# Transformer block with routed experts: row maxima of the attention scores handled in two halves per batch, with values and roundings moved to ScalarE

### What does this kernel compute?

```python
B, L, D, HEADS, DHEAD = 4, 256, 256, 16, 16           # experts: 8, top 2, hidden 512
mod = (silu(c) @ Wmod).reshape(4, 6, 1, 256)
sa, ca, ga, sb, cb, gb = (mod[:, i] for i in range(6)) # |ga|, |gb| raised to at least 0.25
h = layernorm(x) * (1 + ca) + sa
q, k, v = h @ Wq + bq, h @ Wk + bk, h @ Wv + bv        # in 16 heads of 16
a = softmax(einsum('blhd,bLhd->bhlL', q, k) / 16)
attn = einsum('bhlL,bLhd->blhd', a, v) @ Wo + bo
x = x + ga * attn
h = layernorm(x) * (1 + cb) + sb
logits = h @ gate; weights, experts = top_k(logits, 2); weights = softmax(weights)
moe = sum over the two experts e of weight_e * ((silu(h @ w0[e]) * (h @ w1[e])) @ wo[e])
out = x + gb * moe
```

### What was edited?

- The maxima of a batch are taken in two halves of four steps `g` each: `score` goes through the first four head pairs for both query tiles, then the last four. Each half is transposed, negated, split and moved into `qs` by its own DMAs. `mx` and `mneg` are laid out for it.
- The first half of batch b+1 is handled at step 4 of batch b, the second at its end. `score_T` waits for the first half at step 0 and for the second at step 4.
- `weighted(b, 3)`, the copy of its result and the routing ranks and places move behind the first `score_T` of the next batch.
- ScalarE copies the values out of PSUM, without their bias. That bias, times Wo, is added once to the output bias: two more matmuls ahead of the projections of batch 1, and one VectorE addition. For batches 2 and 3 ScalarE writes also the rounded part of h.
- VectorE's remainders of batch 1's q and k go into its sequence of batch 0's row maxima.
- On SyncE's queue the loads of experts 0 and 1 come before the third stack, one load of an expert comes between the two halves, and for batch 1 the four broadcasts of the gates come between the two halves.

The hunks that only declare a buffer or semaphores (`bv_b` to `bv_c`, `mx`, `bias_ps`, `bias_ok`, `hhi_ok`, `m_in`) are left out in part.

```diff
@@ -109,7 +109,7 @@
         rstd = sb("rstd", [P, 2, T], F32)
         mhalf = sb("mhalf", [P, QT], F32)
         euler = sb("euler", [P, QT], F32)
-        mx = sb("mx", [P, 2, QT, HEADS], F32)
+        mx = sb("mx", [P, 2, 2, QT, NG], F32)
         attn_at = top[0]
         whi = sb("whi", [P, 4, KC, D], F32R)
         wlo = sb("wlo", [P, 4, KC, D], F32R)
@@ -123,7 +123,7 @@
         olo = at("olo", [P, KC, L], F32R, top[0])
         hlo = sb("hlo", [P, KC, L], F32R)
         qk = sb("qk", [P, 4, KC, L], F32R)
-        mneg = sb("mneg", [HEADS, 2, L], F32R)
+        mneg = sb("mneg", [NG, 2, L], F32R)
         stack_end = top[0]
         oT = at("oT", [P, HEADS // 4, L], F32, late + 16384)
         on = at("on", [P, QT, D], F32, late + 20480)
@@ -320,9 +323,9 @@
         x2_out = sem("x2_out")
         out_done = sem("out_done")
 
-        def landed(b):
-
-            return 64 * (b // 2 + 1)
+        def landed(b, half):
+
+            return 64 * (2 * b + half + 1)
 
         def stack_rows(engine, b, hp):
@@ -385,7 +388,8 @@
                     sp.dma_start(bqk[:, i, m:m + 1],
                                  bias.rearrange("(g4 m d) c -> m d c g4", m=2, d=DH)[m],
                                  allow_slow_non_contiguous=True).then_inc(small_in, 16)
-            sp.dma_start(bv_b[:], bv.partition_broadcast(P)).then_inc(small_in, 16)
+            sp.dma_start(bv_c[:], bv.rearrange("(k p) -> p k", p=P),
+                         allow_slow_non_contiguous=True).then_inc(small_in, 16)
             sp.dma_start(bo_b[:], bo.partition_broadcast(P)).then_inc(small_in, 16)
             sp.dma_start(gate_sb[:], rows(gate)).then_inc(small_in, 16)
             for k in range(KC):
@@ -397,15 +401,15 @@
             def stack(b):
                 stack_rows(sp, b, 0)
 
-            def maxima(b):
-
-                p = b % 2
+            def maxima(b, half):
+
+                n = NG // 2
                 for i, ready in enumerate((mhi_ok, mlo_ok)):
-                    sp.wait_ge(ready, b + 1)
+                    sp.wait_ge(ready, 2 * b + half + 1)
                     for hp in range(2):
                         r = HR * hp + RS - 1 + RS * i
-                        sp.dma_start(qs[hp][b % 3][r:r + 1, :, :].bitcast(F32),
-                                     mneg[NG * hp:NG * hp + NG, i, :].bitcast(F32)).then_inc(m_in[p], 16)
+                        sp.dma_start(qs[hp][b % 3][r:r + 1, n * half:n * half + n, :].bitcast(F32),
+                                     mneg[n * hp:n * hp + n, i, :].bitcast(F32)).then_inc(m_in, 16)
 
             def keep_x2(b):
@@ -424,37 +428,42 @@
 
             stack(0)
             stack(1)
-            stack(2)
-            maxima(0)
+            experts(0, 2)
 
             sp.wait_ge(pad_ok, 2)
             sp.dma_start(acc_d[B * L:B * L + P], h2T[:, 0, :]).then_inc(pad_out, 16)
             sp.dma_start(h2_d[B * L:B * L + P], h2T[:].rearrange("p k t -> p (k t)")).then_inc(pad_out, 16)
             sp.dma_start(info_d.rearrange("(r p) c -> r p c", p=P), pad_info[:]).then_inc(pad_out, 16)
+            maxima(0, 0)
+            stack(2)
+            maxima(0, 1)
 
 
             sp.wait_ge(gate_rows, 2)
             for i, (r, c) in ((GA, (32, 0)), (SBI, (32, D)), (CB1, (64, 0)), (GB, (64, D))):
                 sp.dma_start(mod_d[i], mrow[r:r + B, c:c + D]).then_inc(mod_out, 16)
-            sp.wait_ge(mod_out, 64)
-            sp.wait_ge(wsplit_ok, 4)
-            for i in range(4):
-                sp.dma_start(gates[:, i], mod_d[i].partition_broadcast(P)).then_inc(gates_in, 16)
-            sp.wait_ge(gates_in, 64)
             for b in range(B):
                 if b == 1:
                     stack(3)
-                if b >= 2:
-                    sp.wait_ge(t_ps, NG * b)
-                experts(*((0, 2), (2, 1), (3, 2), (5, 3))[b])
-                if b == 1:
                     sp.wait_ge(hT_ps, B)
                     sp.wait_ge(h_ok, B)
                     load_wex(NE - 1, 1)
-                if b and b + 1 < B:
-                    keep_x2(b - 1)
+                elif b:
+                    sp.wait_ge(t_ps, NG * b)
+                    experts(*((3, 1), (5, 3))[b - 2])
                 if b + 1 < B:
-                    maxima(b + 1)
+                    maxima(b + 1, 0)
+                    if b:
+                        keep_x2(b - 1)
+                        experts(2 * b, 1)
+                    else:
+                        sp.wait_ge(mod_out, 64)
+                        sp.wait_ge(wsplit_ok, 4)
+                        for i in range(4):
+                            sp.dma_start(gates[:, i], mod_d[i].partition_broadcast(P)).then_inc(gates_in, 16)
+                    maxima(b + 1, 1)
+                if b == 0:
+                    sp.wait_ge(gates_in, 64)
                 sp.dma_start(h2_d[L * b:L * b + L, D:2 * D].rearrange("(t p) d -> p t d", p=P),
                              gates[:, GB, b, :].unsqueeze(1).broadcast_to([P, QT, D])).then_inc(gb_out, 16)
@@ -557,7 +566,7 @@
             stack(2)
 
             pool.wait_ge(gates_in, 64)
-            pool.wait_ge(small_in, 112)
+            pool.wait_ge(bias_ok, 1)
             for b in range(B):
                 link(nc.gpsimd.tensor_tensor(gbo[:], bo_b[:], gates[:, GA, b, :], ALU.mult))
                 pool.wait_ge(h1n_ok, b + 1)
@@ -662,9 +671,26 @@
                 act.wait_ge(modT_ok, 1)
                 if b:
                     act.wait_ge(h_ok, b)
+                if b >= 2:
+                    act.wait_ge(v_ps, b)
                 for k in range(KC):
+                    if b >= 2:
+                        nc.scalar.activation(hhi[:, k, :], ps_wk[:, k, :], ACT.Identity, scale=modT[:, 2 + k, b:b + 1],
+                                             bias=modT[:, k, b:b + 1]).then_inc(hhi_ok, 1)
                     nc.scalar.activation(hT[:, k, :], ps_wk[:, k, :], ACT.Identity, scale=modT[:, 2 + k, b:b + 1],
                                          bias=modT[:, k, b:b + 1]).then_inc(hT_ok, 1)
+
+            def keep_v(b):
+
+                act.wait_ge(v_ps, b + 1)
+                if b == 0:
+                    act.wait_ge(ones_ok, 1)
+                elif b == B - 1:
+                    act.wait_ge(va_last_ok, 1)
+                for t in range(QT):
+                    last = nc.scalar.activation(values(b)[:, t, :, 0:DH],
+                                                ps_v[:, t, :].rearrange("p (h d) -> p h d", h=HEADS), ACT.Copy)
+                last.then_inc(va_ok, 1)
 
             def keep_qk(b):
@@ -679,11 +705,11 @@
                                                     bias=bqk[:, i, m:m + 1])
                     last.then_inc(ready, 1)
 
-            def maxima(b):
-                act.wait_ge(mT_ps, b + 1)
-                if b:
-                    act.wait_ge(m_in[(b - 1) % 2], landed(b - 1))
-                nc.scalar.activation(mneg[:, 0, :], ps_w[0:HEADS, 0:L], ACT.Copy, scale=-1.0).then_inc(mhi_ok, 1)
+            def maxima(b, half):
+                act.wait_ge(mT_ps, 2 * b + half + 1)
+                if b or half:
+                    act.wait_ge(m_in, landed(b, half) - 64)
+                nc.scalar.activation(mneg[:, 0, :], ps_w[0:NG, 0:L], ACT.Copy, scale=-1.0).then_inc(mhi_ok, 1)
 
             def exponentials(b, g):
                 u = NG * b + g
@@ -736,6 +762,7 @@
             fill_ks(1)
             keep_qk(0)
             modulate(1)
+            keep_v(0)
             act.wait_ge(mod_ps, 2)
             for n in (1, 2):
                 nc.scalar.activation(mrow[32 * n:32 * n + B, :], ps_s[0][32 * n:32 * n + B].rearrange("p a b -> p (a b)"),
@@ -746,30 +773,36 @@
             zero_qs(1, 1)
             keep_qk(1)
             modulate(2)
+            keep_v(1)
             fill_ks(2)
             zero_qs(2, 0)
-            zero_qs(2, 1)
             keep_qk(2)
             modulate(3)
+            keep_v(2)
+            maxima(0, 0)
+            zero_qs(2, 1)
             keep_qk(3)
-            maxima(0)
+            keep_v(3)
+            maxima(0, 1)
             for b in range(B):
                 for g in range(NG):
                     exponentials(b, g)
+                    if b and g == 0:
+                        keep_o(b - 1, 1)
+                    if g == 4 and b + 1 < B:
+                        maxima(b + 1, 0)
                     if b:
                         if g == 2 - (b == B - 1):
                             split_o(b - 1)
                         elif g == 5 + (b == B - 1):
                             keep_h2T(b - 1)
-                        elif g == 7:
-                            if b + 1 < B:
-                                maxima(b + 1)
-                            exp_gap(b - 1)
                     if g == 5:
                         keep_o(b, 0)
-                if b == 0:
-                    maxima(1)
-                keep_o(b, 1)
+                if b + 1 < B:
+                    maxima(b + 1, 1)
+                if b:
```

(118 more changed lines are left out.)

### What does the profiler show before the change?

One profiled execution on the slowest core, in us unless ns is written; L12 is line 12 of the kernel. 1 busy time (PEld: TensorE's weight loads), 2 busy tenths in 40 slices (PEclk: granted clock), 3 DMA queues, 4 the chain that ended last, 5 costly groups with the idle time before them and its releaser, 6 DMA issues.

```text
span 315.2 us, 5032 instructions
## 1 busy us (share of the span) xinstructions
PE 249.7 (79%) x1528; PEld 204.2 (65%) x1528; DVE 203.6 (65%) x454; ACT 152.7 (48%) x215; POOL 130.2 (41%) x136
## 2 busy tenths in 40 slices
PE   6694958796597697787644969999999999999920
PEld 6474857663575475575533757888888888888810
DVE  2786787865167778535768458767777777777300
ACT  6768604352244252546441345475757566666200
POOL 5486120008701221041326254756565747465330
PEclk9998678699597899879655589999999999999995
DMA  6964560278971191189102972253534344444314
GB/s 222 267 176 116 147 177 2 73 266 293 243 178 67 56 250 35 35 230 246 64 2 74 341 255 52 51 94 62 101 55 99 59 96 61 94 66 86 36 19 148
DMA packets 33624, 39.32 MB, mean 125 GB/s; under 512 B 10925, under 2 KB 25725, under 8 KB 33534
## 3 DMA queue, kind: packets, MB, share of 16 engines
q1 hardware_dynamic: 26334, 25.19, 27.9%
q0 software_dynamic: 7200, 13.29, 19.7%
q10 hardware_dynamic: 64, 0.52, 0.4%
HBM read 25.80 MB, written 7.78 MB: 107 GB/s over the span
## 4 chain that ended last, share of the span: by engine, by line
PE 54%; DVE 14%; DMA 13%; issue 6%; SPq 6%; POOL 2%; ACT 2%; POOLq 1%; ACTq 0%; DVEq 0%
PE ps_t L1229 22%; PE ps_s L1521 12%; PE ps_t L1299 5%; PE ps_s L1276 4%; DMA wex<-L_ffn_wo_kernel 3%; DMA qs<-mneg 3%; PE ps_pv L1312 3%; PE ps_pv L1512 3%; DMA w_raw<-L_attn_Wq 2%; DVE mx L908 2%; DMA ks<-qk 2%; PE ps_w L1229 2%; SPq L342 1%; PE ps_s L1484 1%; SPq L407 1%
## 5 line engine op out<-in xcount | busy, mean ns | idle before, releaser
L616 POOL DMA_INDIRECT mixture_sums<-ys,ets x23 | 46.8, 2035 | 46.4 <-DMA mixture_sums<-ys,ets 26.1
L1166 DVE TENSOR_TENSOR elo<-w,ehi 128x1024 fp32r<-128x1024 f32 x46 | 54.4, 1221 | 6.3 <-issue 4.6
L908 DVE TENSOR_REDUCE mx<-ps_s 128x2 f32<-128x512 f32 x64 | 41.3, 684 | 21.5 <-PE ps_s L1276 21.5
L693 ACT ACTIVATE probs<-ps_t 128x1024 f32<-128x1024 f32 x32 | 32.1, 1024 | 39.8 <-PE ps_t L1299 39.8
L789 ACT ACTIVATE ehi<-w 128x1024 fp32r x46 | 46.1, 1053 | 5.1 <-DVE texp_i L1045 4.1
L1521 PE MATMUL ps_s<-wex,iT 128*128 x184 | 43.7, 381 | 3.3 <-DMA wex<-L_ffn_wo_kernel 2.5
L1229 PE MATMUL ps_t<-ehi,xhi 128*128 128x512 f32 x92 | 40.1, 436 | 1.2 <-issue 0.7
L1276 PE MATMUL ps_s<-ks,qs 128*128 128x256 f32 x128 | 28.7, 344 | 13.8 <-DVE mx L908 12.7
L1521 PEld LDWEIGHTS ps_s<-wex,iT 128*128 128x128 f32 x184 | 33.2, 190 | 7.4 <-issue 3.8
L1229 PE MATMUL ps_t<-ehi,xlo 128*128 128x512 f32 x92 | 37.7, 410 | 0.0
L1229 PE MATMUL ps_t<-elo,xhi 128*128 128x512 f32 x92 | 37.4, 406 | 0.0
(11 more groups left out here) (191 smaller groups left out, 438.6 us busy)
## 6 DMA issues: line engine op xcount, KB each, us to landing
w<-L_ffn_w_kernel SPq DMA_DIRECT2D x16, 512.0 KB, 7.1
wex<-L_ffn_wo_kernel SPq DMA_DIRECT2D x8, 512.0 KB, 8.8
gates<-mod_scratch SPq DMA_DIRECT2D x4, 512.0 KB, 5.3
wmod_sb<-L_wmod SPq DMA_DIRECT2D x3, 512.0 KB, 5.3
qs<-qk SPq DMA_DIRECT2D x12, 128.0 KB, 3.2
qs<-qk POOLq DMA_DIRECT2D x12, 128.0 KB, 3.4
ks<-qk POOLq DMA_DIRECT2D x12, 128.0 KB, 4.3
ks<-qk SPq DMA_DIRECT2D x12, 128.0 KB, 4.3
```

What stands on the lines that cost most here:

```text
L616: nc.gpsimd.indirect_dma_start(out=acc_d, out_offset=bass.IndirectOffsetOnAxis(ap=ets[par][:, TOK:TOK + 1], axis=0), in_=ys[par][:], in_of ...
L693: nc.scalar.activation(probs[:, g % 4], ps_t[g % 2][:], ACT.Exp, scale=1.0 / DH).then_inc(exp_ok, 1)
L908: nc.vector.reduce_max(mx[:, b % 2, qt, NG * hp + 2 * gg:NG * hp + 2 * gg + 2], ps_s[hp][:], AX.X).then_inc(mx_ok, 1)
L1166: nc.vector.tensor_tensor(elo[par][:, k, :], w01[:, bass.ds(e, 1), k, :].rearrange("p e f -> p (e f)"), ehi[par][:, k, :].bitcast(F32), AL ...
```

### How long did it take before?

| | before |
|---|---|
| median of 3 runs | 315.69 us (315.2 to 320.29) |
| profiled execution: its own time / its span | 317.0 us / 315.2 us |
| TensorE matmul busy | 249.7 us (79%) |
| VectorE busy | 203.6 us (65%) |
| ScalarE busy | 152.7 us (48%) |
| GpSimd busy | 130.2 us (41%) |
| mean granted TensorE clock | 0.867 |

### What did the forecast say?

Attention was taken as bound by TensorE and, at batch boundaries, the row maxima's round trip; 4 + 8 + 4 + 1 = 17 us, less 3, left 14 us: 301.5 us predicted, 8 times in 10 between 295 and 309.

### Did it help?

Run time went up by 3.1%.

The changed kernel took 326.05 us (median of 4, 325.57 to 328.5) against 317.32 us for the kernel before beside it: ratio 1.0314, 95% interval 1.0209 to 1.0418. It is slower by 3%.

The account below looks back on a forecast made before the run.

Parts of the forecast that it names:

- took off 3 us: Deduction from the 17 us sum, for added shared PSUM buffer uses at step 4 and expert and gate loads before second halves.
- gaps of 4.7, 9.9 and 4.6 us: TensorE said to stand before batch 0, between batches 0 and 1, and between 1 and 2, around the row maxima's round trip.
- sketch of a slower kernel: Second halves queue behind loads, stalling TensorE at step 4 by up to 7.41 us; ScalarE delays exponentials: 318 us; slower 0.03.
- First boundary: Gap before batch 0's transposed scores, 53.29 to 57.97: 4 us of 4.7 expected back.
- Second boundary: Gap between batches 0 and 1, 72.60 to 82.54, with 7.41 us of maxima DMA: 8 us of 9.9 expected back.
- Later boundaries: Batches 1 to 2 and 2 to 3: 2 us back each, as reductions keep VectorE near its limit and expert choice stays.
- ScalarE's taking of values and roundings: In batch 0's scores: frees VectorE, 1 us net after the bias matmuls.
- what attention saves reaches the end: After attention: the 14 us left should reach the kernel's end, since the experts wait for attention's end.

### Why was the prediction wrong?

**Main cause of the measured outcome.** The change takes away the waits of the transposed scores for the row maxima (7.6 us before, none after), but two reorderings that came with it make two waits that are longer in sum. The third stack of queries and keys (batch 2's), issued late on SyncE and held by a zeroing that ScalarE does late, keeps ScalarE from taking batch 3's q and k until 52.96 us; TensorE waits 6.2 us and then has the half clock for 15 us. The broadcasts of the gates, issued at 76.2 in place of 62.6 us, shift GpSimd's in-order list by 13.5 us, so that the reciprocal root of batch 0's second norm comes 6.4 us after its input, and TensorE waits 7.3 us. With the third stack alone put back the ratio to the kernel before fell from 1.0314 to 1.0011 (320.2 us); with the gates alone put back to 1.0112 (318.3 us); with both put back to 0.982 and, in a second run, 0.9894 (0.9832 to 0.9957, 312.2 us). The rest of the change is thus a gain of 1 to 2%, and the reorderings cost 4 to 5%. Only 2.7 of the 8.9 us by which the changed kernel's span is longer stand at the last transposed score; the others come behind attention, where TensorE waits for the experts' last weights (last paragraphs of this section).

**The failed step: the prediction let the first half of the maxima travel early and priced what stood ahead of the second halves, but not what the reordering left behind them.** It took off 3 us for more uses of a shared buffer and for loads ahead of the second halves, and put what slips back at nothing. With both halves of batch 1 behind 2 MB of gates no transposed score waited for its maxima, and the shared buffer made the transposes of the maxima wait 1.7 us once, in batch 0's scores, and 0.4 us or less at a time after it. The cost lay in the work that was moved back on the queues of SyncE, ScalarE and GpSimd: a stack whose landing frees a buffer (6.2 us of wait), and gates whose landing starts a list of GpSimd (7.3 us).

**The prediction also misread the gaps: it priced them as if TensorE stood still in them.** The gaps of 4.7, 9.9 and 4.6 us lie between two entries of a chain of waits, and TensorE did other work in them. In the kernel before (each window with its length and the busy time of PE, PEld, DVE, ACT, POOL, granted clock, DMA share, GB/s):

```profile
53.29:57.97 4.68, 1.47 (x9) 0.86 (x8) 4.39 (x10) 1.66 (x2) 0.00 (x0) 0.89 0.11 31
72.60:82.54 9.94, 3.11 (x28) 1.88 (x28) 3.58 (x7) 0.97 (x2) 8.30 (x13) 0.74 0.90 287
103.91:108.54 4.63, 2.21 (x26) 1.20 (x26) 4.09 (x24) 1.17 (x3) 0.35 (x1) 0.96 0.03 6
```

Of the first gap 3.2 us were idle, of the second 6.8, of the third 2.4. The forecast took back 4, 8 and 2 us, of the first two more than there was to take.

**The sketch of a slower kernel (second halves behind the loads stall TensorE at step 4, 318 us) missed too.** The trace after has no such wait; ScalarE's long wait, 8.85 us, was for the third stack's landing, not for the landing of a half.

**First boundary: 4 us were forecast, and 1.2 us came** (the first transposed score at 56.8 for 58.0). The halves did what they were for: from the last transpose of batch 0's maxima to the first transposed score it took 0.7 us in place of 5.0. But that transpose came 3.1 us later than before, behind the wait of 6.2 us. And even with both orders put back, where the first transposed score came at 50.1 (53.5 in the other execution), the second half of batch 1's maxima was transposed 21.0 us after that of batch 0, where the kernel before took 19.3 us. VectorE had not been idle in the gap of 4.7 us: it did four row maxima in it (54.72 to 57.27) and began to raise the gates' magnitudes to their bound at 57.31. Without the gap TensorE waits for the same work, 2.81 us in one piece in the kernel with both orders put back and the loads of experts 0 and 1 moved late. Intervals from one batch's last transpose of maxima to the next batch's, in us, worked out from the traces:

| | batch 0 | batch 1 | batch 2 |
|---|---|---|---|
| before | 19.3 | 32.1 | 26.6 |
| changed | 21.3 | 30.5 | 26.2 |
| third stack alone put back | 20.9 | 31.8 | 27.2 |
| gates alone put back | 20.4 | 25.9 | 27.3 |
| both put back, first run | 20.7 | 24.8 | 26.9 |
| both put back, second run | 21.0 | 25.9 | 27.3 |
| both put back, loads late | 19.4 | 26.0 | 27.3 |

**Second boundary: 8 us were forecast.** The mechanism was right, the size was not: the gap of 9.9 us, in which TensorE was idle for 6.8, is gone in the changed kernel. The late gates took most of it back (batch 1 took 30.5 us for 32.1); with the gates alone put back the interval is 6.2 us shorter than before, and with both orders put back as well (7.3 in the other execution).

**Later boundaries: 2 us each were forecast, and next to nothing came.** Batch 2's interval is 26.2 us changed and 26.9 to 27.3 with both orders put back, for 26.6 before. TensorE's wait for `h2r` in it is 2.1 us in place of 1.2; the diff puts its norm one row maximum later in VectorE's order. From the last transpose of batch 3's maxima to the last transposed score it took 16.1 us before, 15.8 changed, and 14.7 with both orders put back (second run), the last with a granted clock of 1.00 in place of 0.89; whether the halves have a part in it isn't shown.

**That ScalarE's taking of values and roundings gives 1 us net** was not tried by itself. With both orders put back the last transpose of batch 0's maxima came at 49.3 and 52.8 us in two executions, and at 53.0 before; so far apart, they don't tell.

**That what attention saves reaches the end** held for part of it. With both orders put back attention's last transposed score came 9.0 us sooner, the kernel's end 5.0. From the start of the experts' first down projection to the end of the span it took 130.6 us and 127.3 before. TensorE had waited 4.7 us for the experts' last weights (2.5 before) and made the first eight down matmuls in 3.77 us, at the lower clock, for 1.99. In the changed kernel this wait is 9.9 us: TensorE had its other work done at 184.3 us, 1.0 us sooner than before, and the last weights were issued 3.6 us later (181.6) and took 2.7 us longer to land (12.5 for 9.7). With the half clock behind it, this takes the loss from 2.7 us at the last transposed score to 6.3 us at the first down projection and 8.9 us at the end:

```profile
194.20 3.42 PE L1567 MATMUL ps_s<-wex,iT 128*128 x8 [9.91 <-DMA wex<-L_ffn_wo_kernel]
201.13 1.89 PE L1567 MATMUL ps_s<-wex,iT 128*128 x8
```

The Trainium skill, TensorE: Matmul & The Clock Gate, Part 1, says that an idle TensorE falls to half rate, and that there are only two rates. The trace agrees: eight of these matmuls take 3.42 us behind the wait and 1.89 us seven microseconds later. Why the landing took longer no run here tells; with both orders put back the wait itself was 8.4 us in one execution and 4.7 in the other.

### What carries over to other kernels?

When work is moved forward on an engine's or a DMA queue's list, price what it is moved ahead of: find for each thing that slips back what its landing frees (a buffer, another engine's list), and how much slack that list has; here a slack of 10.5 us on GpSimd was used up by a slip of 13.5. A gap between two entries of a chain of waits is not idle time of the engine: read its busy time in that window before pricing it. And a pause in one engine is a gain only as far as the engine that it waits for next is idle in it too; read both rows of the same stretch. When a bundle of changes comes out slower, put back its reorderings one at a time before giving up the idea.

### What did the runs show of the hardware?

A pause can be followed by a loss of clock that lasts longer than the pause: behind the 6.2 us wait the granted clock was 0.51 for 15 us of nearly continuous work (12.4 us busy), and behind a wait of 2.9 us (both orders put back, second run) it was 0.54 from 51.5 to 65 us. With the wait at 0.7 us it was 1.00 from 50 to 58 us. The kernel before had the lower level too in this stage, 0.52 from 58 to 64 us.

That half clock was cheap here: batch 0's interval took 21.0 us at a granted clock of 0.67 (both orders put back, second run), and 19.4 us at 0.91 (the loads of experts 0 and 1 moved late besides). One thing that the traces show beside it: from 50 to 58 us VectorE was the fuller engine in both, busy 6.4 us with TensorE 5.7 in the first and 7.0 with 4.3 in the second. That this is why it was cheap is inferred.
